# A bidirectional sequence model inside a vision transformer: two directions as one written-out sequence of sixteen tiles

**Profiler page.** The page is one execution under the profiler, slowest core; times in us unless marked ns, Lnnn a source line. Parts: engine busy times, 40 slices in busy tenths (PEclk is TensorE's granted clock), DMA queues, the critical chain, the costliest instruction groups (busy, mean ns, idle before and its releaser), DMA issues. The chain is left out here.

```text
span 3443.3 us, 35603 instructions
## 1 busy us (share of the span) xinstructions
PE 2611.6 (76%) x11340; PEld 1920.0 (56%) x11340; DVE 1738.9 (51%) x2602; ACT 1003.7 (29%) x2234; POOL 1000.2 (29%) x835
## 2 busy tenths in 40 slices
PE   7897079896677775777777655887898899982997
PEld 5555057674555553455555342776566666762776
DVE  2344324124999998499999854333223224432222
ACT  2202023104545553454555323222111112221211
POOL 0100475112543451255345111000314213313221
PEclk9786589657888988688898855675999876665999
DMA  9000123310000000000000000002103000013112
GB/s 204 9 0 32 68 79 109 89 40 1 0 1 0 0 0 0 0 1 1 0 0 0 1 19 9 1 0 64 38 27 94 10 1 0 1 30 120 41 35 64
DMA packets 86022, 102.29 MB, mean 30 GB/s; under 512 B 12025, under 2 KB 79496, under 8 KB 84933
## 3 DMA queue, kind: packets, MB, share of 16 engines
q1 hardware_dynamic: 71814, 75.18, 8.5%
q0 software_dynamic: 14080, 25.46, 2.2%
HBM read 57.77 MB, written 45.87 MB: 30 GB/s over the span
## 5 line engine op out<-in xcount | busy, mean ns | idle before, releaser
L1800 DVE TENSOR_TENSOR_SCAN mamba_f_state<-mamba_f_decay,mamba_f_inject 128x774 f32<-128x774 f32 x128 | 250.1, 1954 | 7.3 <-ACT mamba_f_decay L1696 6.5
L1800 DVE TENSOR_TENSOR_SCAN mamba_b_state<-mamba_b_decay,mamba_b_inject 128x774 f32<-128x774 f32 x128 | 250.0, 1953 | 7.4 <-ACT mamba_b_decay L1696 6.5
L1629 PE MATMUL mamba_b_y_ps<-mamba_b_seen,mamba_ident 128*128 128x258 f32 x768 | 218.6, 427 | 3.4 <-DVE mamba_b_seen L1807 2.8
L1629 PE MATMUL mamba_f_y_ps<-mamba_f_seen,mamba_ident 128*128 128x258 f32 x768 | 218.5, 426 | 3.4 <-DVE mamba_f_seen L1807 2.8
L1696 ACT ACTIVATE mamba_b_decay<-mamba_b_dt,mamba_b_A 128x256 f32<-128x256 f32 x384 | 164.8, 497 | 32.8 <-POOL mamba_b_dt L1552 26.5
L1696 ACT ACTIVATE mamba_f_decay<-mamba_f_dt,mamba_f_A 128x256 f32<-128x256 f32 x384 | 164.8, 497 | 32.8 <-POOL mamba_f_dt L1552 26.6
L1629 PEld LDWEIGHTS mamba_b_y_ps<-mamba_b_seen,mamba_ident 128*128 128x128 f32 x768 | 157.4, 219 | 29.3 <-DVE mamba_b_seen L1807 3.6
L1629 PEld LDWEIGHTS mamba_f_y_ps<-mamba_f_seen,mamba_ident 128*128 128x128 f32 x768 | 157.3, 219 | 29.3 <-DVE mamba_f_seen L1807 3.6
L2349 POOL TENSOR_TENSOR collab_keys<-collab_k_all,collab_mixing 108x1548 f32<-108x1548 f32 (+1 forms) x32 | 89.9, 2831 | 231.6 <-PE collab_s_ps L2606 146.0
L1602 PE MATMUL mamba_f_b_ps<-mamba_f_parts,mamba_sel 128*128 128x258 bf16 x128 | 40.0, 313 | 151.7 <-DVE mamba_f_seen L1807 151.0
L1602 PE MATMUL mamba_b_b_ps<-mamba_b_parts,mamba_sel 128*128 128x258 bf16 x128 | 40.0, 313 | 151.6 <-DVE mamba_b_seen L1807 150.9
(11 more groups left out here) (689 smaller groups left out, 6132.5 us busy)
## 6 DMA issues: line engine op xcount, KB each, us to landing
grouped_xs<-embed_empty SPq DMA_DIRECT2D x1, 7720.0 KB, 41.1
grouped_mlp_rows<-grouped_xs SPq DMA_DIRECT2D x20, 386.0 KB, 3.5
grouped_x_tok<-grouped_z SPq DMA_DIRECT2D x16, 384.0 KB, 5.9
geluexp_up<-in_geluexp_up SPq DMA_DIRECT2D x1, 4608.0 KB, 26.5
geluexp_down<-in_geluexp_down SPq DMA_DIRECT2D x1, 4608.0 KB, 37.4
shared_xs<-embed_empty SPq DMA_DIRECT2D x1, 3860.0 KB, 58.9
geluexp_xs<-embed_empty SPq DMA_DIRECT2D x1, 3860.0 KB, 43.0
shared_mlp_rows<-shared_xs SPq DMA_DIRECT2D x10, 386.0 KB, 3.4
```

The costliest lines, as they stand in the source:

```text
L1629: mm = pe.matmul(y_ps[:, c, 0:MT], ident[:], seen[:, n % 2, c, :], start=(n == 0), stop=(n == STATES - 1))
L1800: dve.tensor_tensor_scan(flat[0], flat[1], flat[2], 0.0, ALU.mult, ALU.add).then_inc(sem["scanned"], 1)
```

**Starting point.**

- median of 3 runs: 3459.04 us (3455.52 to 3487.1)
- profiled execution, its own time: 3445.02 us
- its span, first to last instruction: 3443.3 us
- PE busy: 2611.6 us (76%)
- DVE busy: 1738.9 us (51%)
- ACT busy: 1003.7 us (29%)
- POOL busy: 1000.2 us (29%)
- mean granted TensorE clock: 0.782

**Reference program.**

```python
xz = x @ in_w.T
u, z = jnp.split(xz, 2, axis=-1)
uc = _silu(conv_b + sum((pad[:, k:k + L, :] * conv_w[:, k] for k in range(4))))
dt, Bm, Cm = jnp.split(uc @ xproj_w.T, [12, 28], axis=-1)
dt = softplus(dt @ dt_w.T + dt_b)
# over the tokens, for each channel d and state n, A = -exp(A_log):
h = exp(dt_t[:, :, None] * A) * h + (dt_t * u_t)[:, :, None] * B_t[:, None, :]
y = einsum('bdn,bn->bd', h, C_t)
out = (y + uc * D_skip) * _silu(z) @ out_w.T
```

**Modification.** Both directions become one stage. A tile index runs from 0 to 15; tiles 8 to 15 are the backward direction, and weights, shifts, the scan's direction and the base of the output are looked up by the index (`of(t)`, `back(t)`). The hardware loop goes; all sixteen tiles are written out with constant semaphore values. A and the diagonals get a leading dimension for the direction and are both made in the prologue. As the backward scan has its zero decay at the other end of an item, ScalarE clears that column in the four decay slots once, at tile 8.

In `SLOTS` the x projection and the step-size projections go one state earlier, and the two output projections now follow them together; the flags go from state 9 to state 8 with them.

```diff
-FLAGS_AT = 9
+FLAGS_AT = 8
...
-    SLOTS = [("conv", 0), ("conv", 1), ("conv", 2), None, ("out", 0), ("xd", 0), ("dt", 0), ("dt", 1),
-             ("dt", 2), ("out", 1), ("z", 0), ("z", 1), ("z", 2), ("u", 0), ("u", 1), ("u", 2)]
+    SLOTS = [("conv", 0), ("conv", 1), ("conv", 2), None, ("xd", 0), ("dt", 0), ("dt", 1), ("dt", 2),
+             ("out", 0), ("out", 1), ("z", 0), ("z", 1), ("z", 2), ("u", 0), ("u", 1), ("u", 2)]
...
-    LAST = MTILES - 1
+    STEPS = 2 * MTILES
+    LAST = STEPS - 1
...
-    def run(engine, body):
-
-        body(0, 0, True, False)
-        with engine.Fori(0, (MTILES - 2) // 2) as i:
-            body(2 * i + 1, 1, False, False)
-            body(2 * i + 2, 0, False, False)
-        body(LAST, LAST % 2, False, True)
+    def run(body):
+        for t in range(STEPS):
+            body(t, t % 2, t == 0, t == LAST)
+
+    def back(t):
+        return t >= MTILES
+
+    def of(t):
+        return weights["b" if back(t) else "f"]
...
-            return ds(t * MT, MT)
+            return slice(t % MTILES * MT, (t % MTILES + 1) * MT)
...
-                                piece((t + 2) % MTILES, p, kind, c, w0 + i)
+                                piece(min(t + 2, LAST), p, kind, c, w0 + i)
...
-                act.activation(A[:], A_log[:], ACT.Exp).then_inc(sem["a_ready"], 1)
-                act.wait_ge(sem["a_ready"], 2)
+                for d, w in enumerate((weights["f"], weights["b"])):
+                    act.activation(A[:, d], w["A_log"][:], ACT.Exp).then_inc(sem["a_ready"], 1)
+                act.wait_ge(sem["a_ready"], 3)
...
+                def decays(t, n, q):
+                    a, b = (0, N - 1) if back(t) else (1, N)
+                    slot = n % (AHEAD + 2)
+                    items = dt[:, q].rearrange("p c (b n) -> p c b n", b=MG)
+                    if t == MTILES and n < AHEAD + 2:
+                        act.activation(decay[:, slot, :, :, b:N], items[:, :, :, b:N], ACT.Copy, scale=0.0)
...
-                for c in range(IC):
-                    for k in range(DCONV):
-                        dve.tensor_scalar(diag[:, c, k, :], ident[:], cols[:, c, k:k + 1], None,
-                                          ALU.mult).then_inc(sem["consts"], 1)
-                dve.wait_ge(sem["a_ready"], 1)
+                for d, w in enumerate((weights["f"], weights["b"])):
+                    for c in range(IC):
+                        for k in range(DCONV):
+                            dve.tensor_scalar(diag[:, d, c, k, :], ident[:], w["cols"][:, c, k:k + 1], None,
+                                              ALU.mult).then_inc(sem["consts"], 1)
+                dve.wait_ge(sem["a_ready"], 2)
...
-        for which in ("f", "b"):
-            mamba(nc, xn, mout, dict(weights[which], ident=ident, sel=sel, loaded=loaded), which)
+        mamba(nc, xn, mout, weights, ident, sel, loaded)
```

More of the change, by code:

```diff
@@ L1413, with mamba @@
 SILU_AT = 3
-FLAGS_AT = 9
+FLAGS_AT = 8
 COLLECT_AT = 12
 SMALL = 1 / 32
-def mamba(nc, xn, mout, w, which):
-    back = which == "b"
+def mamba(nc, xn, mout, weights, ident, sel, loaded):
     PREP = [("u", 0), ("u", 1), ("u", 2), ("conv", 0), ("conv", 1), ("conv", 2), ("xd", 0),
             ("dt", 0), ("dt", 1), ("dt", 2), ("z", 0), ("z", 1), ("z", 2)]
-    SLOTS = [("conv", 0), ("conv", 1), ("conv", 2), None, ("out", 0), ("xd", 0), ("dt", 0), ("dt", 1),
-             ("dt", 2), ("out", 1), ("z", 0), ("z", 1), ("z", 2), ("u", 0), ("u", 1), ("u", 2)]
+    SLOTS = [("conv", 0), ("conv", 1), ("conv", 2), None, ("xd", 0), ("dt", 0), ("dt", 1), ("dt", 2),
+             ("out", 0), ("out", 1), ("z", 0), ("z", 1), ("z", 2), ("u", 0), ("u", 1), ("u", 2)]
     PER_STEP = len(PREP) + 2
-    LAST = MTILES - 1
+    STEPS = 2 * MTILES
+    LAST = STEPS - 1
     LOADED = 16 * 14
@@ L1449, in pieces_before @@
         return len(PREP) + IC if first else 2 * len(PREP) + IC + PER_STEP * (t - 1)
-    def run(engine, body):
-        body(0, 0, True, False)
-        with engine.Fori(0, (MTILES - 2) // 2) as i:
-            body(2 * i + 1, 1, False, False)
-            body(2 * i + 2, 0, False, False)
-        body(LAST, LAST % 2, False, True)
[L1459 to L1463, removed]
+    def run(body):
[5 more added lines that the diff above has]
+        return weights["b" if back(t) else "f"]
+    with Stage(nc, "mamba_scan") as st:
+        A = st.sb("A", [128, 2, IC, STATES])
+        diag = st.sb("diag", [128, 2, IC, DCONV, 128])
         upad = st.sb("upad", [128, IC, MG, N + 2 * (DCONV - 1)])
@@ L1564, in body @@
                         prepare(t + 1, 1 - p, w0 + at["xd", 0] + 1, first)
-                run(pool, body)
+                run(body)
             @block.tensor
@@ L1582, in piece @@
                         for k in range(DCONV):
-                            shift = 2 * (DCONV - 1) - k if back else k
-                            mm = pe.matmul(work_ps[:, 0:MT].rearrange("p (b n) -> p b n", b=MG), diag[:, c, k, :],
+                            shift = 2 * (DCONV - 1) - k if back(t) else k
+                            mm = pe.matmul(work_ps[:, 0:MT].rearrange("p (b n) -> p b n", b=MG), diag[:, int(back(t)), c, k, :],
                                            upad[:, c, :, shift:shift + N], start=(k == 0), stop=(k == DCONV - 1))
@@ L1645, in body @@
                             add_seen()
-                run(pe, body)
+                run(body)
                 for m in range(2):
@@ L1739, in body @@
                         silu_z()
-                run(act, body)
+                run(body)
                 act.wait_ge(sem["mout_ready"], LAST)
@@ L1774, in collect @@
                     dve.wait_ge(sem["work_read"], read)
-                    base = mout if back else xn
+                    base = mout if back(t) else xn
                     dve.tensor_tensor(mout[:, :, tile(t)], o[:], base[:, :, tile(t)],
@@ L1795, in body @@
                                 inject[:, n % 2].rearrange("p c n -> p (c n)")]
-                        if back:
+                        if back(t):
                             flat = [x[:, ::-1] for x in flat]
@@ L1817, in body @@
                             collect(t - 1, pieces_before(t, first) + at["out", 1] + 1)
-                run(dve, body)
+                run(body)
                 gate(LAST, LAST % 2)
```

29 lines of the change are left out of this document (13 added, 16 removed).

**Predicted.** VectorE's own work plus its standstills were taken to bound the stage. Savings of 57.43 + 0.77 + 28.5 - 3.1 = 83.6 us gave 3361.4 from the profiled 3445.02, put at 3375 for the median; range 3350 to 3406.

**Outcome.** The edit saved 1.4% of the run time.

| | before | after |
|---|---|---|
| median, same chip | 3458.85 us (3455.52 to 3487.1, 4 runs) | 3416.87 us (3405.5 to 3435.76, 4 runs) |
| profiled execution | 3445.02, span 3443.3 | 3425.41, span 3423.7 |

The ratio is 0.9859 [0.9816, 0.9902]: a gain of 1.4%, clear of no change, but 3417 lies above the range of 3350 to 3406. The page's first part, against the earlier trace rows, shows VectorE 23 us shorter and POOL 56 us longer.

What follows compares the result with a forecast made beforehand.

Steps and rivals of the forecast that it cites:

- The seam: Between the directions: 125.69 us become one ordinary tile, 57.43 saved, and 0.77 more on the backward direction's first tile.
- The shift: Projections and flags one state earlier in each tile: 1.9 us a tile, 28.5 over fifteen; bounds nothing to 40.
- The tile's length: Steady tile, inject to inject: 66.4 us instead of 68.26, 36.36 to the flags and 30.0 after.
- The walk: POOL's and VectorE's instructions laid out after the flags' start, taking turns; next tile's inject at 30.0 us.
- the wait of 0.8: VectorE's wait for POOL's `dtu` at a tile's end: 0.8 us remain of 2.7.
- the exclusion eats the shift: Rival: POOL's moved chain lengthens scans as much as the wait shrinks, or a broadcast comes late; 3404 us, chance 0.2.
- The prologue: Twelve extra diagonals on VectorE delay ACT's first copy: 3.1 us lost, 5.3 as the other bound.
- The instruction supply: Sixteen written-out tiles: price taken as 0; rival that fetching instructions makes it slower, 3493 us, chance 0.03.
- The base: Whole kernel: 83.6 us off the profiled 3445.02 gives 3361.4; runs' median 14 us above, so forecast 3375.

Runs made afterwards that it cites:

- busy_pe: Changed kernel plus two idle TensorE products, results not used, behind the pieces of states 3 to 7 of each tile; 3378.71 us, ratio to before 0.9762.
- before again: The kernel before, unchanged, profiled once more; 3465.44 us, 0.9893 [0.9816, 0.997] against itself on the same chip.
- after again: The changed kernel run a second time, nothing edited (its second execution); 3413.01 us, ratio to before 0.9854.

**Why the prediction was wrong, point by point.**

- **The seam: right.** 58.1 measured alone, 58.2 forecast.
- **The shift: the step that failed.** "PE and ACT issue the same instructions in the same order around it; the wait of 1.3 at the flags therefore stays". The same instructions, but not at the same clock: TensorE fell to 1.2 GHz before the third projection. The wait became 3.3 in most tiles, and the term of 28.5 measured 1024.60 - 1015.89 = 8.7, in the second execution 14.2. With the clock held it is 1024.60 - 993.14 = 31.5, and the kernel as a whole at 3379 and 3381 where 3375 was forecast. The trace of the kernel before had the case, and I never read it by state: in the first tile of each direction, of which I took only the length (69.0), the clock falls at the projections too (states 6 and 7 below, then VectorE's wait), and the wait at the flags is 3.7 instead of 1.3.

```profile
847.84:851.77 3.93, 3.23 (x10) 1.73 (x10) 3.93 (x5) 0.52 (x2) 2.81 (x3) 0.67 0.00 0
851.77:855.17 3.40, 3.27 (x9) 2.18 (x9) 3.40 (x5) 1.15 (x3) 0.00 (x0) 0.50 0.02 5
```

```profile
862.35 0.57 DVE L1760 TENSOR_SCALAR mamba_f_small<-mamba_f_soft 128x774 f32<-128x774 f32 x1 [3.69 <-ACT mamba_f_soft L1680]
```

- **The tile's length: right, its inside not.** Where the clock holds a tile is 66.24; forecast 66.4, with 30.0 from the flags to the inject (measured 30.3). The walk holds to 0.1 us up to `log * flag`, which ends at 21.3. Behind it the forecast had scan 14 lengthened, and it was not: POOL's instructions were. So the last seen ended 1.5 us earlier than forecast and `dtu` 0.4 later. The timelines of the short tile, against the earlier trace rows:

```profile
965.59 0.68 DVE L1773 TENSOR_TENSOR mamba_mout<-mamba_scan_o,xn 96x516 f32<-96x516 f32 x1
...
969.38 3.60 POOL L1543 TENSOR_TENSOR mamba_scan_log<-mamba_scan_log,mamba_scan_series 128x774 f32<-128x774 f32 x1
...
969.60 1.75 DVE L1797 TENSOR_TENSOR_SCAN mamba_scan_state<-mamba_scan_decay,mamba_scan_inject 128x774 f32<-128x774 f32 x1
...
973.06 3.35 POOL L1545 TENSOR_TENSOR mamba_scan_dt<-mamba_scan_pre,mamba_scan_log 128x774 f32<-128x774 f32 x1
...
978.35 0.96 DVE L1783 TENSOR_TENSOR mamba_scan_inject<-mamba_scan_dtu,mamba_scan_b_ps 128x774 f32<-128x774 f32 x1 [2.60 <-POOL mamba_scan_dtu L1548]
```

  The collect is 0.68, as forecast. But `log + series`, 0.22 us ahead of a scan just as in the earlier trace rows, now takes 3.60 and the scan 1.75. So the wait of 0.8 that I expected is 2.6; that the tile still has the forecast length is luck, as the two misses nearly cancel.
- **The rival "the exclusion eats the shift" (0.2)** had nearly the right time for the wrong reason: tiles of 68 us, but by the clock. busy_pe decides that, since the exclusion is in it unchanged. No broadcast is late in the long tile's waits.
- **The prologue: 3.1 forecast, 4.5 measured** from the diagonals' start to the first inject (50.86 to 55.35). Against the earlier trace rows, the second twelve diagonals take 2.43 and the first copy is 7.79 after the start instead of 5.41: 2.4 of it.

```profile
795.73 2.43 DVE L1748 TENSOR_SCALAR mamba_scan_diag<-mamba_ident,mamba_cols_b 128x128 f32<-128x128 f32 x12
...
798.31 0.39 ACT L1656 ACTIVATE mamba_scan_upad<-mamba_scan_work_ps 128x258 f32<-128x258 f32 x1 [4.45 <-DVE mamba_scan_A L1751]
```

  The other 2.1 is in the first wait at the flags (28.1 here, 26.3 in the second execution, 26.0 before): it is not the constants' price. Most of it is the clock again. The second convolution of the prologue takes 3.81 us here, at a clock of 0.50, and took 2.01 before, at 1.00; in the second execution of the changed kernel it takes 2.01 too. TensorE's timeline after, and then before:

```profile
808.32 3.81 PE L1577 MATMUL mamba_scan_work_ps<-mamba_scan_upad,mamba_scan_diag 128*128 128x258 f32 x8 [0.57 <-ACT mamba_scan_uc L1656]
```

```profile
785.36 2.01 PE L1584 MATMUL mamba_f_work_ps<-mamba_f_upad,mamba_f_diag 128*128 128x258 f32 x8 [0.57 <-ACT mamba_f_uc L1662]
```

- **The instruction supply: right.** Four packets on each queue over the first three tiles, against five in the earlier trace rows, and no tile over 68.3.
- **The base.** The sum of the sequence model's change is +4.5 - 66.8 - 1.3 = -63.6 against -83.6 forecast: 20 of the 42 us between forecast and result. The other 22 lie outside it. Profiles alike in the attention (369.6 us) are before again and after again: spans 3458.2 and 3387.7, 70.5 apart, of which 69.0 are the sequence model with its norm. That the medians are only 42 and 48 us apart is left open; the attention has 370 to 400 us in either kernel, with clocks of 0.76 and 0.70 in the two rows above, and what decides between them was not tried. The times of either kernel fall into two groups: the changed one has five of its ten runs at 3389 to 3408 and five at 3425 to 3439, the one before, in the 20 runs beside those, 13 at 3440 to 3463 and seven at 3469 to 3492. So one median lies between its groups and the other in its lower group, which would hide some of the gain. That the upper groups are the executions with the long attention is not shown, as only profiled executions show their stages.

**What to carry to other kernels.**

When work is moved to another place in a steady loop, read TensorE's granted clock by step at the new place and in the steps just ahead of it: an engine with slack can still set the time if it slows down where the critical chain passes. Before pricing a shift, ask whether the engine behind the wait is full: here two us at the flags were worth two us a tile, while 2.7 us taken off POOL came back as longer scans. And compare a change by its own stretch in the traces if the rest of the program varies by tens of us.

**What was not expected of the hardware.**

- Idle products make the kernel faster: ten of them in a tile, 22.75 us in fifteen tiles (17.3 against the second execution). The Trainium skill ("TensorE: Matmul & The Clock Gate", section "HAM oscillation — how this bites in real kernels") tells of a clock that falls where TensorE idles while it waits for transfers, so that the work behind starts at the slow level. The traces agree that it falls behind a light state (1.83 and 0.70 us busy of 3.41), here with no transfer waited for. But the same 1.83 stands in tiles 1 and 13 of the changed kernel too, where the clock stays at 1.00: what decides between tiles alike is open.
- POOL's instruction started 0.22 us ahead of a scan lost to it in one kernel and beat it in the other (3.60 and 1.82 us long). The Trainium skill ("SBUF — State Buffer", section "SBUF: two separate sides") says that whichever starts first has the shared pair of ports for its whole instruction. The earlier trace rows agree, the timeline above doesn't, as far as the starts in the trace tell; why is open.
- A scatter stage of 24.0 us in one execution and 46.5 in another, of the same kernel, with no change in its instructions: ahead of the same five instructions ScalarE stood still for 9.2 us in the first and for 29.4 in the second, of which the profile puts 22.4 down to "remote".
